# A graph layer in a software pipeline: the sums of edges and their one-hot move one group ahead

## The diff under test

The sums of edges run for the group two ahead of layer 1, where they ran for the next group; the one-hot is made for the group three ahead, where it was made for the one two ahead. The copy of the sums and their low part keep their places in the turn and go with the sums. At the first group the one-hots of groups 0 and 1 are made in the same turn, and the low part of group 0 stands behind the bounds' subtraction.

```diff
--- before.py
+++ after.py
@@ -608,7 +608,7 @@
                     relu_x(at(1))
                     if not ending:
                         place_b3(at(-1))
-                    copy_agg(at(1))
+                    copy_agg(at(2))
                     std_x(at(3))
                     normalise_rows(at(2))
                     relu_h2(at(0))
@@ -855,14 +855,18 @@
                     negative_mean(at(2))
                     scale_y(at(-2))
                     low_x(at(1))
-                    low_agg(at(1))
+                    if not is_first(at(2)):
+                        low_agg(at(2))
                     normalise(at(2))
                     if is_first(at(2)):
                         copy_first_located()
-                    make_one_hot(at(2))
+                        make_one_hot(at(2))
+                    if not is_first(at(3)):
+                        make_one_hot(at(3))
                     if is_first(at(2)):
                         for k in range(1, TILES):
                             subtract_bounds(k)
+                        low_agg(at(2))
                     if is_first(at(1)):
                         copy_located()
                     if is_last(at(-2)):
@@ -1048,7 +1052,7 @@
                         wait_for_weights()
                     layer1(at(0))
                     turn_x(at(1))
-                    sum_windows(at(1))
+                    sum_windows(at(2))
                     if is_first(at(1)):
                         turn_dst(range(1, TILES), y_ps[1])
                         keep_clock_up(6)
```

## The computation

```python
N_NODES, N_EDGES, D = 50000, 50000, 128      # dst is sorted
h = jnp.maximum(_layernorm(x), 0.0)
agg = jax.ops.segment_sum(edge_attr, dst, num_segments=N_NODES)
h = jnp.concatenate([h, agg], axis=-1)
h = jax.nn.relu(h @ W1 + b1)
h = jax.nn.relu(h @ W2 + b2)
h = h @ W3 + b3
return x + _layer_norm(h, ln_gamma, ln_beta)
```

## Where the time went without the edit

| | |
|---|---|
| median of 3 runs | 535.24 us (535.11 to 535.67) |
| profiled execution | 535.8 us, span 534.2 us |
| TensorE busy, matmul | 503.1 us (94%) |
| VectorE busy | 499.6 us (94%) |
| ScalarE busy | 489.6 us (92%) |
| GpSimd busy | 360.6 us (67%) |
| sums of edges, matmul | 144.7 us in 1176 instructions |
| low part of the sums, VectorE | 67.3 us in 98 instructions, 2.7 us idle before them |
| copy of the sums, ScalarE | 58.5 us in 98 instructions, 3.9 us idle before them |
| one-hot, VectorE | 68.3 us in 98 instructions, 0.0 us idle before them |

### Its profile

The page is one execution under the profiler, slowest core; times in us unless marked ns, Lnnn a source line. Parts: engine busy times, 40 slices in busy tenths (PEclk is TensorE's granted clock), DMA queues, the critical chain, the costliest instruction groups (busy, mean ns, idle before and its releaser), DMA issues.

```text
span 534.2 us, 15272 instructions
## 1 busy us (share of the span) xinstructions
PE 503.1 (94%) x3185; PEld 417.3 (78%) x3185; DVE 499.6 (94%) x2013; ACT 489.6 (92%) x1675; POOL 360.6 (67%) x408
## 2 busy tenths in 40 slices
PE   3599999999999999999999999999999999999980
PEld 2478888888888888888888877888888888888860
DVE  5889999999999999999999999999999999999952
ACT  2279999999999999999999999999999999999980
POOL 5537767767767767767767757677677677677541
PEclk9999999999999999999999999999999999999995
DMA  4456656655655655655655655566566556556211
GB/s 128 114 144 188 196 180 190 200 181 170 196 185 169 197 184 168 196 183 171 197 183 170 198 166 176 170 183 194 173 183 194 172 183 193 183 182 198 90 60 37
DMA packets 102113, 91.15 MB, mean 171 GB/s; under 512 B 13160, under 2 KB 89445, under 8 KB 102084
## 3 DMA queue, kind: packets, MB, share of 16 engines
q0 software_dynamic: 15760, 51.43, 29.4%
q1 hardware_dynamic: 86324, 39.41, 26.4%
HBM read 65.19 MB, written 25.60 MB: 170 GB/s over the span
## 4 chain that ended last, share of the span: by engine, by line
PE 84%; DVE 9%; ACT 2%; issue 2%; POOL 1%; DVEq 0%; ACTq 0%; POOLq 0%
PE agg_ps L1005 22%; PE h_ps L1028 15%; PE y_ps L1038 14%; PE h_ps L1018 9%; PE h_ps L1019 8%; PE h_ps L1020 8%; PE x_ps L991 7%; DVE result L842 2%; DVE x_hat L798 1%; DVE stats L765 1%; DVE one_hot L823 1%; DVE x_lo L808 1%; ACT squares L588 1%; DVE mean_var L774 0%; ACT x_hat L537 0%
## 5 line engine op out<-in xcount | busy, mean ns | idle before, releaser
L470 POOL TENSOR_TENSOR x_keep<-x_in,beta_all 128x512 f32<-128x512 f32 x98 | 124.7, 1273 | 61.0 <-DVE neg_mean L789 58.2
L1005 PE MATMUL agg_ps<-one_hot,edges 128*128 128x88 f32 (+1 forms) x1176 | 144.7, 273 | 0.0
L1005 PEld LDWEIGHTS agg_ps<-one_hot,edges 128*128 128x128 f32 x1176 | 140.3, 193 | 0.2 <-DVE one_hot L823 0.2
L1038 PEld LDWEIGHTS y_ps<-w3c,h 128*128 128x128 f32 x784 | 102.8, 191 | 48.2 <-issue 45.9
L300 POOL TENSOR_TENSOR result<-result,x_keep 128x512 f32<-128x512 f32 x97 | 123.2, 1270 | 10.4 <-DVE result L842 7.7
L842 DVE SCALAR_TENSOR_TENSOR result<-y_ps,rstd,gamma_all 128x128 f32<-128x128 f32 x392 | 110.4, 345 | 2.2
L1038 PE MATMUL y_ps<-w3c,h 128*128 128x128 f32 x784 | 103.4, 275 | 1.4 <-ACT y_ps L580 1.4
L1028 PE MATMUL h_ps<-h,w2s 128*128 128x512 f32 x196 | 104.2, 613 | 0.1
L588 ACT ACTIVATE squares<-y_ps 128x128 f32<-128x128 f32 x392 | 102.8, 286 | 0.0
L305 POOL DMA_DIRECT2D out_dram<-result x97 | 54.6, 562 | 59.9 <-POOL result L300 56.1
L588 ACT ACTIVATION_READ_ACCUMULATOR squares<-y_ps 128x1 f32 x392 | 86.0, 219 | 0.0
(11 more groups left out here) (108 smaller groups left out, 744.6 us busy)
## 6 DMA issues: line engine op xcount, KB each, us to landing
edges<-in_edge_attr_dram SPq DMA_DIRECT2D x588, 64.0 KB, 2.0
x_in<-in_x_dram POOLq DMA_DIRECT2D x98, 256.0 KB, 3.7
out_dram<-result POOLq DMA_DIRECT2D x97, 256.0 KB, 2.6
dst_i<-in_dst_dram SPq DMA_DIRECT2D x1, 195.3 KB
out_dram<-result SPq DMA_DIRECT2D x1, 168.0 KB
w<-in_L_gnn_W_dram SPq DMA_DIRECT2D x2, 64.0 KB, 2.4
dst_win<-in_dst_dram,row_i POOLq DMA_INDIRECT x5, 2.5
w2s<-in_L_gnn_W_dram SPq DMA_DIRECT2D x1, 64.0 KB, 2.5
```

Source lines behind the costliest of these rows:

```text
L470: pool.tensor_tensor(kept(t), x_in[:, t.ring(X_BUFS), :].rearrange("p (r f) -> p r f", r=ROWS), beta_all[:, :].unsqueeze(1).to_broadcast([ ...
L1005: last = pe.matmul(sums[:, :, q:q + n], edges[:, t.ring(EDGE_BUFS), w, :], hots[:, w, :, 0:n], start=True, stop=True)
L1038: last = pe.matmul(y[:, r * P:(r + 1) * P], h2[:, t.ring(PAIR), r * P:(r + 1) * P], w3c[:, :], start=False, stop=(r == ROWS - 1), skip_gro ...
```

## A guess before measuring

The prediction took the loop as bound by busy engines whose work stays (VectorE 98.26, ScalarE 98.91 of 100 us), counting 0 there; 3.0 us lost at the start minus 0.9 at the end gave 2.1 on 535.24, about 537.3 us, range 533 to 539.5.

## On the chip

Change in run time: +0.94%.

The changed kernel takes 540.77 us (median of 6 executions, 537.98 to 542.00), the kernel before, timed beside it, 535.17 us (6 executions, 534.66 to 535.67): a ratio of 1.0094, with a 95% interval of 1.0068 to 1.0120. That is 5.6 us slower, where 2.1 us were forecast and a range up to 539.5 us. The profiled execution of the changed kernel took 542.0 us, its span is 540.4 us.

What follows compares the result with a forecast made beforehand.

Steps and rivals of the forecast that it cites:

- right in sign: Whole kernel: slower, about 537.3 us; chance of slower by over 0.2% 0.60.
- the start: First turns: a second sum ahead of the first layer 1 and ScalarE's copy ahead of the normalising cost 3.0 us together.
- the price of ScalarE's copy: At the start: the first sums' copy ahead of the normalising delays the first transposes, a few tenths of a us.
- The other term, the sum ahead: At the start: a second group of sums stands ahead of the first layer 1, costing 2.69 us.
- The loop: Steady loop: VectorE and ScalarE keep their work, so the period stays near 4.98 us per group; counted as 0.
- the strongest other case: Loop through layer 1, sums, copy and low part sets the period: 6.7 us gained, 530.6 us; faster by over 0.2%: 0.22.
- The gain at the end: Last layer 1 needs only the low part of x, not that of the sums: about 0.9 us back.

Runs made afterwards that it cites:

- the old start: The changed kernel with the old order of the first three turns, TensorE keeping its lead: 535.72 us, ratio 1.0018; with the wait added 535.84 us, ratio 1.0022.
- ScalarE's order alone: The changed kernel, but in the turn of the first sums ScalarE normalises group 0's rows before copying the sums: 536.58 us, ratio 1.0025.

## Looking back

### Why the prediction was wrong in size and right in sign

**The main cause is the start, as the prediction had it, but larger.** With the order of the first three turns put back and everything else of the change kept, the kernel took 535.72 us, 0.78 us over the kernel before; the changed kernel, timed again, took 539.15 us, 4.12 us over the kernel before of its own chip. So about 3.3 us of the loss lie in the start. With a wait added that also takes TensorE's lead away, the same edit gave 3.38 us (539.22 to 535.84).

**The step that failed there is the price of ScalarE's copy.** The prediction counted 3.0 us for the start: 2.69 for a sum that now stands ahead, and a few tenths for ScalarE's copy standing ahead of the normalising. The first layer 1 in fact came 4.87 us later (31.71 against 26.84 us), and all 4.87 were there already at the first transposes (26.12 against 21.25 us). The sums began 0.29 us behind the old start of the transposes and took 2.85 us, about as counted; behind them TensorE waited a further 1.73 us for ScalarE: ScalarE had the copy (0.60 us), a square root (0.29) and its two normalising instructions (0.87) to do in this order, before the transposes could start. What was counted as the copy alone was the whole chain behind a copy that ScalarE could not begin before the sums were done. Putting the copy behind the normalising in this one turn took 2.36 us off with the wait (539.22 to 536.86) and 2.57 us without it (539.15 to 536.58): it is the largest part of the start. In the profiles 1.93 or 1.94 us of that lie at the first transposes; the rest is not traced to one wait, and TensorE's products behind them took differently long from one profiled execution to the next (the same six products 1.83 and 1.88 us in the changed kernel, 1.28 with the wait added, 1.01 with the copy behind the normalising, all at a granted clock that reads 1.00). Of the 4.87 us, 4.19 were left at layer 1 of group 3.

The other term, the sum ahead, came out below its 2.69 us: with the copy behind the normalising and the sums still one group ahead, the first layer 1 came 2.37 us (with the wait) and 1.92 us (without it) later than before (29.21 and 28.76 against 26.84 us), and the kernel took 1.92 and 1.55 us more than the kernel before, the small gains in the loop and at the end included. So two misses of opposite sign partly made up for each other in the 3.0 us.

**The loop is as predicted: no gain worth naming.** The prediction held that VectorE and ScalarE keep their work, so that cutting TensorE's wait for the low part brings nothing. From layer 1 of group 3 to that of group 54 the kernel took 254.91 us against 255.30 us before, 0.008 us less per group; the strongest other case, that this wait sets the period and cutting it gives 0.07 us per group and 530.6 us in all, did not come. Two kernels that both have the old start, one with the wait put back and one without it, took 535.84 and 535.72 us. The trace shows that the wait is gone: layer 1 starts at 321.18 us while VectorE ends the low part of that turn at 321.68 us, and the chain that ended last is headed by VectorE with 46%, where TensorE had 84%.

**The gain at the end was put too high.** The prediction gave back 0.9 us, since the last layer 1 no longer needs the last low part. The last two layers 1 lie 4.76 us apart (515.70 and 520.46 us) against 4.91 us before (509.18 and 514.09), and from the last one to the end of the span 19.94 us pass against 20.11: 0.3 us in all. Ahead of the last layer 1 TensorE had waited 0.74 us for ScalarE to deliver layer 2's input, a chain that the low part has no share in. And in the kernel before, the last layer 1 had not waited for that low part: it came 0.19 us behind its end, where some 0.1 us is the rule in the turns before, and 0.81 us behind the start of layer 3, the least in that trace, so that layer 3 itself stood ahead of it.

**A term was missing: a fall of TensorE's clock in the middle.** In every profiled execution of every kernel, one pair of VectorE's normalising instructions near 320 us, which elsewhere in the loop takes 0.6 to 0.9 us, takes some 3 us. In the kernel before, TensorE stood idle for 1.22 us there and went on at full clock. After the change TensorE was ahead of VectorE and stood idle for 1.79 us; then the granted clock was 0.77 over the stretch from 320 to 330 us and 0.89 over the next 10 us, a mix of 1.2 and 2.4 GHz, and the next sums took 2.80 us instead of 1.56. From group 54 to group 60 this put 3.38 us on the lag in one profiled execution and 1.76 us in the other; ten groups later 2.73 and 1.12 us of that were left. It is not in every execution: 6 of 12 of the changed kernel stood at 540.17 us or more with a clock of 0.984 to 0.987, the other six at 537.98 to 539.19 us with 0.989 or 0.990. In the first measurement, with 5.6 us of loss, four of six had it, in the second, with 4.12 us, two of six; so the first measurement is off the forecast by this term as well as by the copy.

The Trainium skill, page "TensorE: Matmul & The Clock Gate", section "HAM oscillation — how this bites in real kernels", describes a wait for data that sends TensorE back to the lower clock, so that the products behind it start slow. The changed kernel's trace agrees in that the products behind the wait start slow (1.79 us idle, then 2.80 us for the sums); the waits that the page describes are for transfers and longer, about 3 to 5 us, and here a shorter one was followed by the fall in both profiled executions of the changed kernel.

**Why the clock fell there stays open.** With the lead taken away by a wait and the late start kept, the idle time was 1.22 us, the sums behind it took 1.53 us, and the mean clock was 0.989 or 0.990 in all 5 executions. With the lead kept and the start made earlier, the idle time was 1.81 us (the old start) and 1.80 us (ScalarE's order alone), and both profiled executions ran on at full clock; no execution took more than 536.72 us (of 10) and 536.94 us (of 11). So in the profiled executions neither the lead nor the late start brought the fall alone.

For executions that were not profiled only the time and the mean clock are on record, and the mean also holds the low clock behind the last products (0.50 over 525 to 530 us in the kernel before). Readings of 0.986, which the two slower executions of the changed kernel had in its second measurement, stand in 1 of 10 executions with the old start, in 3 of 11 with ScalarE's order, and in 2 of 9 with the old start and the wait, where TensorE has no lead; these two took 536.97 and 537.02 us, the other seven 535.17 to 536.31. None of the 37 executions of the kernel before that were timed beside these kernels read below 0.987. So smaller falls in other kernels, and without the lead, are not excluded. What of the late start counts, for instance the place in time of the idle stretch, was not tried.

**What is left of the change** with the old start, 0.78 us, fits the trace: the sums of two groups then stand in one turn, and layer 1 of group 1 comes at 32.82 us against 32.13 us before.

### What to carry to other kernels

Moving a stage one group ahead changed the first turns of this pipeline most: follow each engine's order there instruction by instruction, since an instruction that waits (here ScalarE's copy, 5.34 us of idle time) holds everything that its engine has behind it, and that cost 2.4 to 2.6 us when the sums came one turn sooner. The wait that was cut on TensorE gave nothing in a loop where VectorE was busy for 98 of 100 us; it let TensorE run ahead and wait elsewhere. Where single executions split into groups, read the granted clock of each before the median is explained.

### What the runs showed of the hardware that was not expected

- The same idle time of TensorE was followed by a fall of the granted clock in the profile of one kernel (1.79 us, then 0.77 over the stretch) and by none in that of another (1.81 us, then full clock).
- One normalising instruction of VectorE is held for about 2.7 us at the same group of every kernel here (2.97 us for the pair in the changed kernel, 2.98 us in the kernel before). What holds it was not tried. In both kernels GpSimd had stood idle for 2.75 us before it issued the load of x just ahead of it.
